# Head-aligned key chunks, chunk sums on GpSimd and one denominator round in a cross-attention and mixture-of-experts kernel

## The chip, the cores and the metric

The kernel runs on one core of a Trainium2 chip (trn2). Times are device microseconds of one launch. The kernel before was run three times: 206.07 us median, 204.39 to 206.44. Engines are called PE (TensorE, matmul), DVE (VectorE), ACT (ScalarE), Pool (GpSimd) and SP (SyncE, which here only issues transfers).

## What is computed

```python
x = x + attention(layernorm(x), ctx)       # x (4, 512, 128), ctx (4, 77, 96), 16 heads of 8
    q = (x @ wq + bq), k = (ctx @ wk + bk), v = (ctx @ wv + bv)
    scores = q k^T / sqrt(8);  attn = softmax(scores) over the 77 keys
    out = (attn v) @ wo + bo
x = x + moe(layernorm(x))                  # 16 experts of width 64, top 2, and a shared expert of 128
    logits = x @ router_w.T
    top_i = the two largest of (logits + router_bias);  weights = softmax(their values)
    out = sum over experts of weight * (silu(x gate) * (x up)) down  +  shared expert
```

## The kernel before, in words

The four batch entries ("batches" 0 to 3 below) are 512 tokens each; a step of batch b is written `kind` + b. All engines follow one hand-written list of steps, `ORDER`, expanded to `PLAN`: every engine runs through it in that order and does its own share of each step, and semaphores alone hold them together. So an instruction that waits holds up all that stands behind it on its engine. Six PSUM banks are handed out in turn to the steps; `po` and `pd` are two more banks, for the weighted values and the denominators. `pd` also takes the expert outputs (`down`).

The 16 heads are four groups (gr 0 to 3) of four. A head has 8 of the 128 rows, so a group's keys are laid block-diagonally into `k_bd`, 4 heads x 77 keys = 308 columns, by a masked multiply on Pool (`expand_k`, L327). The steps of one batch:

- `moments`, `norm`: mean and variance on DVE (L460, L463), the reciprocal root on Pool (`inverse_root`, L315 and L318, 0.23 and 1.04 us), the normalised `xn` on DVE (`normalise`, L473, four instructions a batch). `xt`: transposed on PE, split into a high part (ACT) and a low part (DVE). `q`, `place_q`: queries, laid out per group into `q_st`.
- `sq` (16 a batch): scores token by key, 128x308 (L748); DVE reduces each to four negated maxima (`row_maximum`, L544). `place_max` (L555, L556) and `max`: the maxima are transposed and put into unused rows of `q_st`, so that they are subtracted inside the second score matmul.
- `st` (12 a batch, step g is chunk j = g // 4 of group g % 4): scores key by token, one chunk of keys against 512 tokens (L760); ACT takes the exponential into `probs` (L418), a ring of 8 buffers. The 308 columns are cut into chunks of 104, 102 and 102, which don't stop at a head's border.
- `weigh` (3 a batch, one per chunk j): for each group, `probs` times `v_bd` into `po` and `probs` times `v_mask` into `pd` (L777), accumulated over the three chunks. Each fp32 matmul is two instructions in the trace, so a `weigh` is 16. The four groups have 32 columns each and run beside one another.
- `den_copy` (ACT), `den` (PE transposes, DVE reciprocal L610 and spreading L614), `inv` (transposed back), `att_t` (DVE), `wo` (L792), `x2` and the moments of the second layer norm, `midnorm`, `x2t`, `router`, `route` and `combine` (DVE chains of small instructions, L507 to L535), `comb` (transpose of the expert weights).
- `unit` (9 a batch): gate and up projection of an expert pair in three matmuls each (L670 to L672) and `spread` (L678); `down` (L694); `store`.

All input transfers but two are issued by SP in the order of L281 to L300: `ctx_sb` and `wk_sb` (97 partitions each: 96 features and a row of ones for the bias), `cst`, `bq_sb`, `wv_sb` (97), `v_mask`, then `x` of batches 1 to 3 and the rest. ACT issues `x` of batch 0 and `wq`.

Of the kernel before, what the change touches and what calls it, by code (L numbers as in the profile page):

```python
# [16 lines left out]

def build(nc, x, ctx_t, wq, bq, wk, wv, wo, bo, router_t, router_bias, up, gate, down,
# [19 lines left out]
    assert D == P and GK == KC[-1][1] and 2 * F == P and HG * HD == QUAD  # L38

    ctx = ExitStack()  # L40
    with ctx:
# [220 lines left out]
        stored_before = {b: sum(1 for s in PLAN[:PLAN.index(("weigh", b, 0))] if s[0] == "store")  # L262
# [114 lines left out]
        def _(act):  # L377
# [7 lines left out]
            for kind, b, g in PLAN:  # L385
# [25 lines left out]
                elif kind == "st":  # L411
# [4 lines left out]
                    if e >= 8:  # L416
                        act.wait_ge(pv_done, (e - 8) // G + 1)
# [477 lines left out]
```

## Time and profile before

| | before |
|---|---|
| median of 3 runs | 206.07 us |
| span of the profiled execution | 204.0 us |
| PE busy | 176.1 us (86%), 1076 instructions |
| DVE busy | 136.3 us (67%), 387 instructions |
| ACT busy | 94.2 us (46%) |
| Pool busy | 36.1 us (18%), 59 instructions |
| PE and DMA shares of the chain of waits | 76% and 8% |
| largest wait of PE | 16.6 us, for the transfer of `wk_sb`, once |

How to read it: the profile is of one execution, whose span is near the lowest of the three runs. The chain of waits is the work that ended last, followed back from the last instruction through what released each step. A matmul's duration overlaps the next one's, so the spacing of starts is the throughput. "Granted clock" is the share of full speed that PE was given.

### The profile page before, as it was taken

How to read it: one execution, taken by the hardware profiler on the slowest of the kernel's cores; microseconds unless marked ns; L12 is line 12 of the kernel's file. 1: busy time of each engine (PE TensorE's matmuls, PEld its weight loads, DVE VectorE, ACT ScalarE, POOL GpSimd, SP SyncE). 2: the span in 40 equal slices, each digit the busy share in tenths (PEclk: the TensorE clock that was granted, in tenths of full speed). 3: DMA queues.
4: the chain of work that ended last, by engine and by line, in shares of the span. 5: the costliest groups of instructions: out<-in, count | busy, mean ns of one | idle time of the engine just before them, and what ended most of it. 6: DMA issues, size and time to landing. Idle time of an engine off the chain costs nothing.

```text
span 204.0 us, 3090 instructions
## 1 busy us (share of the span) xinstructions
PE 176.1 (86%) x1076; PEld 133.3 (65%) x1076; DVE 136.3 (67%) x387; ACT 94.2 (46%) x162; POOL 36.1 (18%) x59
## 2 busy tenths in 40 slices
PE   0007698899589999999999999999999999999991
PEld 0005376744264668988955688998548888989881
DVE  0401789976956589999763399988208888753751
ACT  2002364895497473123987723169364224532220
POOL 4203594039404000160200000040000200000000
PEclk9999979999999999999999999999999999999998
DMA  2107960000000000000010000000100000010002
GB/s 73 41 26 211 216 156 2 0 3 0 2 2 3 0 0 3 0 2 0 3 51 0 0 3 0 0 2 3 53 0 3 0 0 0 3 53 0 0 0 55
DMA packets 11302, 4.94 MB, mean 24 GB/s; under 512 B 4851, under 2 KB 11189, under 8 KB 11286
## 3 DMA queue, kind: packets, MB, share of 16 engines
q1 hardware_dynamic: 10614, 4.41, 8.5%
q10 hardware_dynamic: 672, 0.33, 0.6%
q8 instruction: 9, 0.15, 0.3%
q14 instruction: 7, 0.06, 0.1%
HBM read 3.69 MB, written 1.05 MB: 23 GB/s over the span
## 4 chain that ended last, share of the span: by engine, by line
PE 76%; DVE 8%; DMA 8%; ACT 3%; issue 2%; POOL 1%; SPq 0%; DVEq 0%
PE bank L694 16%; PE bank L777 9%; PE bank L670 8%; PE bank L672 8%; PE bank L671 8%; DMA wk_sb<-in_wk 8%; PE bank L760 5%; PE bank L659 4%; PE bank L678 4%; PE bank L748 4%; DVE neg_max L544 2%; ACT q_st L409 2%; PE bank L740 2%; PE bank L792 2%; PE bank L704 2%
## 5 line engine op out<-in xcount | busy, mean ns | idle before, releaser
L445 ACT ACTIVATE silu<-bank 128x512 f32<-128x512 f32 x36 | 21.5, 598 | 50.0 <-PE bank L672 49.2
L694 PEld LDWEIGHTS bank<-wd_sb,hid 128*128 128x128 f32 x288 | 35.8, 191 | 1.7 <-issue 0.2
L694 PE MATMUL bank<-wd_sb,hid 128*128 128x128 f32 x288 | 36.5, 275 | 0.0
L544 DVE TENSOR_REDUCE neg_max<-bank 128x4 f32<-128x308 f32 x64 | 26.8, 469 | 8.0 <-PE bank L748 8.0
L493 DVE TENSOR_TENSOR hid_u<-bank,silu 128x512 f32<-128x512 f32 (+1 forms) x33 | 22.1, 670 | 13.8 <-PE bank L672 12.6
L418 ACT ACTIVATE probs<-bank 102x512 f32<-102x512 f32 (+1 forms) x48 | 25.6, 611 | 9.2 <-PE bank L760 5.9
L498 DVE TENSOR_TENSOR hid<-bank,hid_u 128x512 f32<-128x512 f32 (+1 forms) x33 | 22.3, 675 | 1.1
L315 POOL TENSOR_SCALAR var_eps<-mean_var 128x4 f32<-128x4 f32 x8 | 1.9, 243 | 106.5 <-DVE mean_var L463 106.5
L704 PE MATMUL bank<-ctx_sb,wk_sb 97*128 97x308 f32 x8 | 4.5, 721 | 16.6 <-DMA wk_sb<-in_wk 16.6
L760 PE MATMUL bank<-q_st,k_bd 128*102 128x512 f32 (+1 forms) x48 | 16.9, 424 | 0.5 <-ACT q_st L409 0.5
L670 PE MATMUL bank<-x2t_hi,wg_hi 128*128 128x512 f32 x36 | 16.4, 456 | 0.0
L748 PE MATMUL bank<-k_bd,q_st 128*128 128x308 f32 x64 | 16.0, 322 | 0.3 <-ACT q_st L381 0.3
L777 PE MATMUL bank<-probs,v_bd 102*32 102x512 f32 (+1 forms) x96 | 14.5, 603 | 0.0
L672 PE MATMUL bank<-x2t_hi,wu_lo 128*128 128x512 f32 x36 | 14.3, 398 | 0.0
L672 PE MATMUL bank<-x2t_hi,wg_lo 128*128 128x512 f32 x36 | 14.3, 397 | 0.0
L671 PE MATMUL bank<-x2t_lo,wg_hi 128*128 128x512 f32 x36 | 14.3, 396 | 0.0
L671 PE MATMUL bank<-x2t_lo,wu_hi 128*128 128x512 f32 x36 | 14.2, 395 | 0.0
L670 PE MATMUL bank<-x2t_hi,wu_hi 128*128 128x512 f32 x36 | 14.2, 394 | 0.0
L777 PE MATMUL bank<-probs,v_mask 102*32 102x512 f32 (+1 forms) x96 | 14.1, 593 | 0.0
L704 PEld LDWEIGHTS bank<-ctx_sb,wk_sb 97*128 97x128 f32 x8 | 2.4, 330 | 17.3 <-issue 17.3
L748 PEld LDWEIGHTS bank<-k_bd,q_st 128*128 128x128 f32 x64 | 11.3, 192 | 3.0 <-issue 0.8
L678 PE MATMUL bank<-comb_t,sel 128*128 128x512 f32 x32 | 12.6, 395 | 0.0
(107 smaller groups left out, 300.7 us busy)
## 6 DMA issues: line engine op xcount, KB each, us to landing
x_sb<-in_x SPq DMA_DIRECT2D x3, 256.0 KB, 5.0
out_y<-y_sb SPq DMA_DIRECT2D x3, 256.0 KB, 2.3
wg_sb<-in_gate SPq DMA_DIRECT2D x1, 512.0 KB, 4.4
wu_sb<-in_up SPq DMA_DIRECT2D x1, 512.0 KB, 4.6
wd_sb<-in_down SPq DMA_DIRECT2D x1, 512.0 KB, 4.1
x_sb<-in_x ACTq DMA_DIRECT2D x1, 256.0 KB, 5.7
out_y<-y_sb SPq DMA_DIRECT2D x2, 128.0 KB, 2.7
wk_sb<-in_wk SPq DMA_DIRECT2D x1, 194.0 KB
```

The costliest lines, as they stand in the source:

```text
L418: nc.scalar.activation(probs[0:rows, e % 8], bank("st", b, g)[0:rows, :], ACT.Exp, scale=SCALE).then_inc(exp_done, 1)
L445: nc.scalar.activation(silu[:, u % 2], bank("gate", b, g)[:], ACT.Silu).then_inc(silu_done, 1)
L493: nc.vector.tensor_tensor(hid_u[:, u % 2, tok], bank("up", n, p)[:, tok], silu[:, u % 2, tok], ALU.mult).then_inc(hid_u_done, 1)
L498: nc.vector.tensor_tensor(hid[:, u % 3, tok], bank("spread", n, p)[:, tok], hid_u[:, u % 2, tok], ALU.mult).then_inc(hid_ready, 1)
L544: nc.vector.tensor_reduce(neg_max[:, t, g * HG:(g + 1) * HG], bank("sq", b, m)[:, 0:GK].rearrange("p (h k) -> p h k", h=HG), AX.X, ALU.max ...
L670: nc.tensor.matmul(ps[:], hi[:, p], x2t_hi[:, tok], start=True, stop=False)
L671: nc.tensor.matmul(ps[:], hi[:, p], x2t_lo[:, tok], start=False, stop=False)
L672: nc.tensor.matmul(ps[:], lo[:, p], x2t_hi[:, tok], start=False, stop=True).then_inc(ready, 1)
L694: ins = nc.tensor.matmul(acc_of(n, t)[:, t * D:(t + 1) * D], hid[:, u % 3, t * P:(t + 1) * P], wd_sb[:, p], start=(p == 0 and first), stop ...
L748: nc.tensor.matmul(ps[:, 0:GK], q_st[:, b % 2, gr, t * P:(t + 1) * P], k_bd[:, gr, b], start=True, stop=True).then_inc(ready, 1)
L760: nc.tensor.matmul(ps[0:z - a, :], k_bd[:, gr, b, a:z], q_st[:, b % 2, gr], start=True, stop=True).then_inc(ready, 1)
L777: ins = nc.tensor.matmul(out_ps[q, :], lhs[:, q], probs[0:z - a, e % 8], start=(g == 0), stop=(g == NJ - 1))
```

## The change

Keys are padded from 77 to 78 and cut into three chunks of 26 keys of every head (4 x 26 = 104 columns), so that row r of every chunk belongs to the same head. The padding key repeats the last one and is closed by a new constant row: the context tables get a 98th row (98 partitions in place of 97), and `max_st` carries -32768 in one more column. Because the chunks have one mask in common, the probabilities of the three chunks can be added first: Pool does that (`sum_probs`, two adds of 104x512 for each group), and the denominators take one round of matmuls, the new step `weigh_den`, in place of one in each `weigh`. `probs` has 12 buffers, `v_bd` is made by one DVE instruction instead of three, `v_mask` is a third of its size, the row maximum reduces over two axes, and `x2t` and `comb_t` become rings of two.

```diff
-    KC = [(0, 104), (104, 206), (206, 308)]
-    NJ = len(KC)
+    NJ = SK // CK
+    KR = HG * CK
+    NPB = 12
...
-            den_copy0 max1 norm2 den0 xt2 st1 inv0 st1 q2 st1*3 wo0 st1 place_q2*2 midnorm0 place_q2
+            max1 norm2 xt2 st1 weigh_den0 den_copy0 st1 den0 q2 st1 inv0 st1*2 wo0 st1 place_q2*2 midnorm0 place_q2
...
-            st3*2 x_bo3 st3 down1 st3*2 down1 st3*3 store1 comb2 weigh3*2 den_copy3 weigh3 unit2
-            den3 unit2 down2 inv3 unit2 down2 wo3 unit2 midnorm3 down2 unit2 down2 x2t3 unit2 down2
+            st3*2 x_bo3 st3 down1 st3*2 down1 st3*3 store1 comb2 weigh3*3 unit2 weigh_den3 den_copy3 unit2
+            den3 down2 inv3 unit2 down2 wo3 unit2 midnorm3 down2 unit2 down2 x2t3 unit2 down2
...
+            def sum_probs(b, j, gr):
+                e = b * NJ * G + j * G + gr
+                pool.wait_ge(exp_done, e + 1)
+                if j == 1:
+                    if b > 0 and gr == 0:
+                        pool.wait_ge(den_done, b)
+                    nc.gpsimd.tensor_tensor(prob_sum[0:KR, gr], probs[0:KR, (e - G) % NPB], probs[0:KR, e % NPB],
+                                            ALU.add).then_inc(pair_summed, 1)
+                else:
+                    pool.wait_ge(pair_summed, b * G + gr + 1)
+                    nc.gpsimd.tensor_tensor(prob_sum[0:KR, gr], prob_sum[0:KR, gr], probs[0:KR, e % NPB],
+                                            ALU.add).then_inc(prob_summed, 1)
...
+            nc.gpsimd.memset(closed.bitcast(F32), CLOSED).then_inc(zeroed, 1)
...
+                elif kind == "st" and g >= G:
+                    sum_probs(b, g // G, g % G)
...
-                    if e >= 8:
-                        act.wait_ge(pv_done, (e - 8) // G + 1)
-                    nc.scalar.activation(probs[0:rows, e % 8], bank("st", b, g)[0:rows, :], ACT.Exp,
+                    if e >= NPB:
+                        act.wait_ge(pv_done, (e - NPB) // G + 1)
+                        n, old = divmod(e - NPB, NJ * G)
+                        if old < 2 * G:
+                            act.wait_ge(pair_summed, n * G + old % G + 1)
+                        else:
+                            act.wait_ge(prob_summed, n * G + old % G + 1)
+                    nc.scalar.activation(probs[0:KR, e % NPB], bank("st", b, g)[0:KR, :], ACT.Exp,
                                          scale=SCALE).then_inc(exp_done, 1)
...
-                                        bank("sq", b, m)[:, 0:GK].rearrange("p (h k) -> p h k", h=HG),
-                                        AX.X, ALU.max, negate=True).then_inc(max_done, 1)
+                                        bank("sq", b, m)[:, 0:GK]
+                                        .rearrange("p (j h k) -> p h j k", j=NJ, h=HG),
+                                        AX.XY, ALU.max, negate=True).then_inc(max_done, 1)
...
-                    for j, (a, z) in enumerate(KC):
-                        ins = nc.vector.tensor_tensor(v_bd[0:z - a, b, j], v_mask[0:z - a, j],
-                                                      bank("v", b, 0)[0:z - a, j * D:(j + 1) * D], ALU.mult)
-                    ins.then_inc(v_bd_ready, 1)
+                    nc.vector.tensor_tensor(
+                        v_bd[0:KR, b], bank("v", b, 0)[0:KR, 0:NJ * D].rearrange("p (j d) -> p j d", j=NJ),
+                        v_mask[0:KR].unsqueeze(1).to_broadcast([KR, NJ, D]), ALU.mult).then_inc(v_bd_ready, 1)
...
-                    for out_ps, lhs in ((po, v_bd[0:z - a, b, g]), (pd, v_mask[0:z - a, g])):
-                        for gr in range(G):
...
+                    for gr in range(G):
+                        e = b * NJ * G + g * G + gr
+                        pe.wait_ge(exp_done, e + 1)
+                        q = slice(QUAD * gr, QUAD * (gr + 1))
+                        ins = nc.tensor.matmul(po[q, :], v_bd[0:KR, b, g, q], probs[0:KR, e % NPB],
+                                               start=(g == 0), stop=(g == NJ - 1))
                     ins.then_inc(pv_done, 1)
+                elif kind == "weigh_den":
...
+                    for gr in range(G):
+                        pe.wait_ge(prob_summed, b * G + gr + 1)
+                        q = slice(QUAD * gr, QUAD * (gr + 1))
+                        ins = nc.tensor.matmul(pd[q, :], v_mask[0:KR, q], prob_sum[0:KR, gr], start=True, stop=True)
+                    ins.then_inc(den_done, 1)
...
-    ctx_t = np.ones((C + 1, B, SK), x.dtype)
-    ctx_t[:C] = y.transpose(2, 0, 1)
-    wk = np.zeros((C + 1, G, P), x.dtype)
+    ctx_t = np.zeros((C + 2, B, PK), x.dtype)
+    ctx_t[:C, :, :SK] = y.transpose(2, 0, 1)
+    ctx_t[:C, :, SK:] = ctx_t[:C, :, SK - 1:SK]
+    ctx_t[C] = 1.0
+    ctx_t[C + 1, :, SK:] = 1.0
+    wk = np.zeros((C + 2, G, P), x.dtype)
```

**Pool, batch 0.** Here is what stands on Pool between the bias add of batch 0 (`x_bo0`) and the end of the second weight split (`wu_lo`), before:

```order
L369 TENSOR_TENSOR wg_lo<-wg_sb,wg_hi 128x1152
L315 TENSOR_SCALAR var_eps<-mean_var 128x4
L318 TENSOR_TENSOR rstd<-var_eps,minus_half 128x4
L365 CAST sel<-cst 128x1024
L335 TENSOR_TENSOR x2<-x_sb,bo_sb 128x512
L373 TENSOR_TENSOR wu_lo<-wu_sb,wu_hi 128x1152
```

And now, in the changed program:

```order
L347 TENSOR_TENSOR prob_sum<-probs 104x512
L396 TENSOR_TENSOR wg_lo<-wg_sb,wg_hi 128x1152
L347 TENSOR_TENSOR prob_sum<-probs 104x512
L322 TENSOR_SCALAR var_eps<-mean_var 128x4
L325 TENSOR_TENSOR rstd<-var_eps,minus_half 128x4
L347 TENSOR_TENSOR prob_sum<-probs 104x512
L392 CAST sel<-cst 128x1024
L347 TENSOR_TENSOR prob_sum<-probs 104x512
L351 TENSOR_TENSOR prob_sum<-prob_sum,probs 104x512 x2
L357 TENSOR_TENSOR x2<-x_sb,bo_sb 128x512
L351 TENSOR_TENSOR prob_sum<-prob_sum,probs 104x512 x2
L400 TENSOR_TENSOR wu_lo<-wu_sb,wu_hi 128x1152
```

Eight adds are threaded between the weight splits and the small work. The last of them is what `weigh_den0` waits for.

**PE, from the maxima of batch 1 to `wo0`.** The names: `max_st`, `xn`, `den_sb` and `den_rep` are the sources of transposes, `q_st,k_bd` is an `st`. Before:

```order
L659 MATMUL bank5<-cst,max_st 128x128 x4
L659 MATMUL bank0<-cst,den_sb 128x128 x4
L659 MATMUL bank1<-cst,xn 128x128 x4
L760 MATMUL bank2<-q_st,k_bd 104x512
L659 MATMUL bank3<-cst,den_rep 128x128 x4
L760 MATMUL bank4<-q_st,k_bd 104x512
```

After these come the three matmuls of `q2`, three more `st` and `wo0`. And now:

```order
L696 MATMUL bank5<-cst,max_st 128x128 x4
L696 MATMUL bank0<-cst,xn 128x128 x4
L795 MATMUL bank1<-q_st,k_bd 104x512
L821 MATMUL bank7<-prob_sum,v_mask 32x512 x4
L795 MATMUL bank2<-q_st,k_bd 104x512
L696 MATMUL bank3<-cst,den_sb 128x128 x4
```

After these come `q2`, one `st`, the transposes of `den_rep`, two more `st` and `wo0`. The denominators now come out of a round (L821) that depends on Pool, and it stands behind the transposes of `xn`.

**PE, batch 3.** After the transposes of the expert weights (`comb_st`), before:

```order
L777 MATMUL bank6<-probs,v_bd 32x512 x4
L777 MATMUL bank7<-probs,v_mask 32x512 x4
L670 MATMUL bank2<-x2t_hi,wg_hi 128x512
L671 MATMUL bank2<-x2t_lo,wg_hi 128x512
L672 MATMUL bank2<-x2t_hi,wg_lo 128x512
L670 MATMUL bank3<-x2t_hi,wu_hi 128x512
L671 MATMUL bank3<-x2t_lo,wu_hi 128x512
L672 MATMUL bank3<-x2t_hi,wu_lo 128x512
L659 MATMUL bank4<-cst,den_sb 128x128 x4
```

And now:

```order
L807 MATMUL bank6<-probs,v_bd 32x512 x12
L706 MATMUL bank2<-x2t_hi,wg_hi 128x512
L707 MATMUL bank2<-x2t_lo,wg_hi 128x512
L708 MATMUL bank2<-x2t_hi,wg_lo 128x512
L706 MATMUL bank3<-x2t_hi,wu_hi 128x512
L707 MATMUL bank3<-x2t_lo,wu_hi 128x512
L708 MATMUL bank3<-x2t_hi,wu_lo 128x512
L821 MATMUL bank7<-prob_sum,v_mask 32x512 x4
```

Between the last value matmul and the denominator round stands one `unit` of six matmuls.

## Rows read from the trace of the kernel before

**Rows 1.** Windows: stretch, length, busy PE PEld DVE ACT POOL, clock, DMA share, GB/s.
```profile
74.00:100.00 26.00, 26.00 (x164) 22.99 (x163) 24.00 (x58) 9.75 (x17) 5.20 (x8) 1.00 0.01 2
```

**Rows 2.** Timeline of SP: start us, us, the issue of a transfer.
```profile
1.13 0.70 SPq L282 DMA_DIRECT2D wk_sb<-in_wk  x1
1.88 6.00 SPq L283 DMA_DIRECT2D cst<-in_consts  x1
15.38 2.36 SPq L288 DMA_DIRECT2D x_sb<-in_x  x3
```

**Rows 3.** Windows of the start, same columns.
```profile
2.00:3.00 1.00, 0.00 (x0) 0.00 (x0) 0.00 (x0) 1.00 (x1) 0.63 (x1) 1.00 0.88 256
...
4.00:5.00 1.00, 0.00 (x0) 0.00 (x0) 0.00 (x0) 0.00 (x0) 0.00 (x0) 1.00 0.07 24
```

**Rows 4.** Timeline of the start; brackets: idle before, and releaser.
```profile
6.40 0.87 DVE L460 BATCH_NORM_STATS2 stats<-x_sb 128x6 f32<-128x128 f32 x4 [6.40 <-DMA x_sb<-in_x]
8.29 1.04 POOL L318 TENSOR_TENSOR rstd<-var_eps,minus_half 128x4 f32<-128x4 f32 x1
...
16.64 3.42 PE L704 MATMUL bank<-ctx_sb,wk_sb 97*128 97x308 f32 x6 [16.64 <-DMA wk_sb<-in_wk]
...
22.39 0.69 DVE L480 TENSOR_TENSOR xt_lo<-bank,xt_hi 128x512 fp32r<-128x512 f32 x1
```

**Rows 5.** Timeline of PE: one `weigh` of batch 1 and the next step.
```profile
62.30 1.07 PE L777 MATMUL bank<-probs,v_bd 104*32 104x512 f32 x8
...
64.16 0.48 PE L760 MATMUL bank<-q_st,k_bd 128*102 128x512 f32 x1
```

**Rows 6.** Timeline of ACT: the first exponentials of batch 0.
```profile
40.58 2.60 ACT L418 ACTIVATE probs<-bank 104x512 f32<-104x512 f32 x5
```

**Rows 7.** Timeline of Pool in batch 0's stretch.
```profile
48.24 1.04 POOL L365 CAST sel<-cst 128x1024 fp32r<-128x1024 f32 x1
49.25 1.28 POOL L335 TENSOR_TENSOR x<-x_sb,bo_sb 128x512 f32<-128x512 f32 x1
50.83 2.61 POOL L373 TENSOR_TENSOR wu_lo<-wu_sb,wu_hi 128x1152 fp32r<-128x1152 f32 x1 [0.30 <-ACT wu_hi L438]
```

**Rows 8.** Timeline of DVE: the same instructions beside Pool's and alone.
```profile
49.34 1.22 DVE L636 TENSOR_TENSOR rw_st<-rw_sb,rw_st 128x16 fp32r<-128x16 f32 x1
51.76 1.73 DVE L555 CAST max_st<-neg_max 128x64 fp32r<-128x64 f32 x1
88.29 2.08 DVE L473 TENSOR_SCALAR xn<-x,mean_var,rstd 128x128 f32<-128x128 f32 x4
...
134.53 1.11 DVE L473 TENSOR_SCALAR xn<-x,mean_var,rstd 128x128 f32<-128x128 f32 x4
```

**Rows 9.** Timeline of Pool: the key expansion beside the 88.29 row.
```profile
87.33 2.70 POOL L327 TENSOR_TENSOR k_bd<-k_st,cst 128x308 fp32r<-128x308 f32 x4
```

**Rows 10.** Timeline of PE: `wo0`, `x2t0`, `comb0`.
```profile
59.39 1.13 PE L792 MATMUL bank<-wo_sb,att_t 128*128 128x128 f32 x8
66.18 0.66 PE L659 MATMUL bank<-cst,xn 128*128 128x128 f32 x4 [0.47 <-DVE xn L473]
73.95 0.66 PE L659 MATMUL bank<-cst,comb_st 128*128 128x128 f32 x4
```

**Rows 11.** Timeline of batch 2: exponentials, end of the expert weights, `comb1`.
```profile
101.66 3.52 ACT L418 ACTIVATE probs<-bank 104x512 f32<-104x512 f32 x7
108.31 0.22 DVE L535 TENSOR_TENSOR comb_st<-combine,comb_st 128x64 fp32r<-128x64 f32 x1
109.71 0.66 PE L659 MATMUL bank<-cst,comb_st 128*128 128x128 f32 x4
```

**Rows 12.** Timeline of batch 3: exponentials (second half), `comb2`, `den3`.
```profile
141.79 2.08 ACT L418 ACTIVATE probs<-bank 102x512 f32<-102x512 f32 x4
144.17 0.60 PE L659 MATMUL bank<-cst,comb_st 128*128 128x128 f32 x4
152.50 0.60 PE L659 MATMUL bank<-cst,den_sb 128*128 128x128 f32 x4
```

More of the change, by code:

```diff
@@ L15 @@
 EPS = 1e-5
+CLOSED = -32768.0
 def build(nc, x, ctx_t, wq, bq, wk, wv, wo, bo, router_t, router_bias, up, gate, down,
@@ L37, in build @@
     SCALE = float(HD) ** -0.5
-    assert D == P and GK == KC[-1][1] and 2 * F == P and HG * HD == QUAD
+    assert D == P and SK == NJ * CK and KR <= P and 2 * F == P and HG * HD == QUAD
     ctx = ExitStack()
@@ L261, in build @@
                           for n in range(B)}
-        stored_before = {b: sum(1 for s in PLAN[:PLAN.index(("weigh", b, 0))] if s[0] == "store")
+        stored_before = {b: sum(1 for s in PLAN[:PLAN.index(("weigh_den", b, 0))] if s[0] == "store")
                          for b in range(B)}
@@ L432, in _ @@
                 elif kind == "comb":
-                    copy_bank(comb_t[:, b * S:(b + 1) * S], "comb", b, 0, done=comb_t_ready)
+                    if b >= 2:
+                        act.wait_ge(*filled_by("spread", b - 2, NP))
+                    copy_bank(comb_t[:, b % 2], "comb", b, 0, done=comb_t_ready)
                 elif kind == "split_gate":
@@ L678, in gate_up @@
                     nc.tensor.matmul(ps[:], sel[:, 2 * p - 2:2 * p].rearrange("p e f -> p (e f)"),
-                                     comb_t[:, tok], start=True, stop=True).then_inc(ready, 1)
+                                     comb_t[:, n % 2], start=True, stop=True).then_inc(ready, 1)
             def down_proj(n, p):
@@ L715, in _ @@
                         pe.wait_ge(ld["wv"], 16)
-                    for j, (a, z) in enumerate(KC):
-                        ins = nc.tensor.matmul(ps[0:z - a, j * D:(j + 1) * D],
-                                               ctx_rep[:, b].rearrange("c h k -> c (h k)")[:, a:z], wv_sb[:],
+                    for j in range(NJ):
+                        ins = nc.tensor.matmul(ps[0:KR, j * D:(j + 1) * D],
+                                               ctx_rep[:, b, j].rearrange("c h k -> c (h k)"), wv_sb[:],
                                                start=True, stop=True)
@@ L856 @@
             else:
-                wk[C, g, here] = 1.0
-    wv = np.concatenate([a["wv"], a["bv"][None]], 0)
+                wk[C, g, here.start:here.start + 2 * HG] = 1.0
+                wk[C + 1, g, here.start + 2 * HG] = 1.0
+    wv = np.concatenate([a["wv"], a["bv"][None], np.zeros((1, D), x.dtype)], 0)
     row = np.arange(P)
@@ L867 @@
             k_mask[own, g, h] = ((row % QUAD) % HG == h)[own] & ((row % QUAD) < 2 * HG)[own]
-    v_mask = np.zeros((P, len(chunks), D), x.dtype)
-    for j, (lo, hi) in enumerate(chunks):
-        for r in range(hi - lo):
-            v_mask[r, j] = (np.arange(D) % QUAD) // HD == (lo + r) // SK
+            k_mask[QUAD * g + 2 * HG, g, h] = 1.0
+    v_mask = np.zeros((P, D), x.dtype)
+    for r in range(HG * CK):
+        v_mask[r] = (np.arange(D) % QUAD) // HD == r // CK
     pair_rows = np.zeros((P, E), x.dtype)
```

82 lines of the change are left out of this document (45 added, 37 removed).

## The prediction

> **What bounds the kernel now.** I read the page first: PE is busy 86% of the span. The windows then show where the other 14% lie: almost all before 74 us. The five windows from 74 us to 199 us show PE busy for their whole length, like the first of them [rows 1], so there a microsecond of PE work, or a wait of PE, is a microsecond of the end. Three stretches are different. (a) The start: PE does nothing until the transfer of `wk_sb` lands at 16.64 us [rows 4]. (b) 28 to 54 us: DVE (64 row maxima in all, 32 of them here) and the middle norm chain set the pace, PE has holes. (c) 54 to 74 us: PE is nearly full, but `x2t0` waits for `xn` [rows 10], which waits for Pool's reciprocal root. Pool is idle most of the time, which is why work can be given to it at all; the question is what waits for Pool and what Pool holds up.
>
> **Part 1, the tables of 97 rows become 98.** While `ctx_sb` and `wk_sb` are under way, the DMA share is 0.07, about one of 16 engines, at 24 GB/s; a microsecond in which the 128-row `x` moves shows 0.88 and 256 GB/s [rows 3]. The two tables are 311 KB; at 24 GB/s that is 13 us, and `wk_sb` was issued at 1.13 and landed at 16.6 [rows 2, 4]. So a 97-row transfer goes through one engine. 97 is prime; the transfers that spread have 128 rows, which 16 divides. I read this as equal shares of rows, and 98 rows can be cut into 14. Two more things hang on it: the issue of `cst` took 6.00 us, right behind the two tables, and `x` of batches 1 to 3 was issued only at 15.38 [rows 2]. The Trainium skill ("DMA: Bandwidth & Descriptors", how many engines a copy uses) says the same as a rule: the largest number up to 16 that divides the partition counts, so 1 for 97 and 14 for 98; the trace agrees for 97, and no run here shows 98 yet.
>
> What is then late next? `xn` of batch 0 depends on `x`, which lands at 6.40, and on Pool's root at 8.29 to 9.33 [rows 4]; its four instructions take 1.11 [rows 8], so it ends at 10.6. Behind it on DVE stand three `k_st` subtractions (0.46 apart) and the moments of batch 1 (1.27), so `xt_lo` could start at 13.2 instead of 22.39 [rows 4]: 9.2 us. `x` of batch 0 shared its one slow engine with `ctx_sb`; without that it should land up to 2 us earlier. Bounds: 0 (98 rows behave as 97) and 11.2. I take 10.5. All that follows up to 41 us shifts with it, since it is a chain of DVE and PE that has no other transfer to wait for.
>
> **Part 2, PE work.** A `weigh` with both targets takes 64.16 - 62.30 = 1.86 us, half is 0.93 [rows 5]. Twelve halves go, four rounds come: 8 x 0.93 = 7.4 us less PE work. Longer scores (312 for 308 columns), one `v_bd` instruction for three, 104 rows for 102: under 0.5 us together, taken as 0. The two-axis maximum isn't in the trace; nearest is L544 itself at 0.47, I take no difference; were it 10% dearer, 32 of them in stretch (b) would cost 1.5.
>
> **Part 3, what Pool gets.** 32 adds of 104x512. Nearest row: the 128x512 add of `x_sb` and `bo_sb`, 1.28 [rows 7]; I take 1.27 from start to start. Bounds 1.2 and 1.4. Eight adds are 10.2 us a batch, while twelve exponentials come every 0.5 us [rows 6, 11]: Pool is always behind ACT, and the denominators are ready about 10.2 us after the fifth exponential.
>
> *Batch 0* (times of the trace of before; the shift of part 1 comes off at the end). Fifth exponential done at 43.2 [rows 6]. On Pool then: 8 adds 10.2, both roots' pair 1.3, `wg_lo` 2.6 (as `wu_lo`), `sel` 1.0, `x` plus `bo` 1.3 [rows 7]: 59.6. `weigh_den0` waits for it and ends at 60.5. Then copy 0.65, transposes 0.5, reciprocal 0.55, spreading 0.45 (behind `wu_lo`, so 0.2 more), `q2` and transposes, `inv_t` 0.6 behind two ACT items, `att_t` 0.7: `wo0` at 65.5, against 59.4 [rows 10]: +6.1. PE is in order, so it waits.
>
> **Part 4, what Pool holds up on DVE.** `xn` took 1.11 alone and 2.08 beside four key expansions [rows 8, 9]: each of its instructions came through at the end of one of Pool's. The cast of `max_st` started at 51.76 and ended at 53.49, when `wu_lo` ended, and a 16-column add of two SBUF operands took 1.22 beside the 1.28 of `x_bo` [rows 7, 8]. So such a DVE instruction waits for Pool's current one, and beside a train of adds each costs up to 1.28. Reductions and products that read PSUM kept their length. The Trainium skill ("SBUF — State Buffer", on the shared port pair) gives this as an exclusive lock: casts, `tensor_scalar` and two-SBUF-input `tensor_tensor` contend, `tensor_reduce` never. By the two rows on small instructions alone the sum below is the same. The rule speaks against this change, and it names which of the small instructions of `route` and `combine` count.
>
> After `wo0`: x2, moments, root as before give 3.5 + 1.0, so `rstd` at 70.0. Pool then has adds g5 to g8 ready; four `xn` cost four adds, one of them perhaps half: 4.5 instead of 2.1 before. `x2t0` at 74.7 against 66.18: +8.5. PE's own work ends at 70.8, it waits 3.9. The chain to `comb0` (router, ten small DVE instructions) meets the last adds at two places, +1.7, and saves 0.93 of a `weigh`: `comb0` is +9.3. The round of batch 1 is not waited for: +0.9. **Batches 0 and 1: +10.2.**
>
> *Batch 2.* Fifth exponential ends at 104.2 [rows 11], and adds run from there. Seven of the small instructions from the cast of the indices to the last subtraction of `comb_st` read SBUF twice or cast; each waits for one add, until the seven adds that have data are over: 104.2 + 8.9 = 113.1, `comb_st` at 113.6 instead of 108.5 [rows 11]. `comb1` would be reached at 109.0 (one half `weigh` saved, `xt_lo` late) and stands at 113.6 against 109.7: +3.9. The third `weigh` saves 0.93, the round costs it. **+3.9.**
>
> *Batch 3.* Fifth exponential 142.4 [rows 12]. Nine Pool adds (x plus bo is between them): 153.9. `comb2` is held to 149.1 by the same chain (144.17 before), then 2.8 of `weigh` and 1.5 of `unit` reach 153.8: `weigh_den3` ends at 154.8, where before PE was at 152.50 [rows 12]. **+2.3**, and 0.5 for the denominators' chain, which has one `unit` less in front. The 12 buffers free ACT's wait of before, but this gain is inside the Pool wait.
>
> **Sum.** 204.0 - 10.5 + 10.2 + 3.9 + 2.3 + 0.5 = 210.4 us of span. The median of the runs shown lies 2.1 above the span: 212.5. Own range: errors of Pool's price (32 x 0.1, three quarters on the path), of part 1 (-0.7 to +2) and of ties at the lock (+-3) give 206.5 to 218.
>
> **Rivals.**
>
> 1. *Pool's adds don't hold DVE up* (DVE comes first, or slips in between: Pool waits on semaphores between adds, which the key expansions did not). Then `x2t0` is +5.0, batches 0 and 1 +5.0, batch 2 -1.9, batch 3 +2.8: 204.0 - 10.5 + 5.9 = 199.4, reported 201.5. For it: only two rows show small instructions. Against: the `xn` rows. It decides faster as soon as the holds cost under 6 us instead of 11. Half of them: 207. Chance of this side 0.27.
> 2. *98 rows go through one engine too*, or the 6-us issues stay for another reason: no shift or a small one, 212.5 + 8 to 10.5 = 222. For it: nothing here shows 98 rows. Chance 0.08.
> 3. *The round is not late, PE is the bound, all PE work saved counts* and the start too: 206.1 - 10.5 - 7.4 = 188. Against: Pool's sum in batch 0 leaves no way to have the adds before 59. Chance 0.03.
>
> **Numbers.** My forecast has 0.62. 80% are held by 200 to 218: it leaves out rivals 2 and 3 and the ends. Under 1% of change can't be told from none in this kernel. Slower by over 1% (above 208.1): 0.60; within: 0.15; faster: 0.25.
>
> **What would show it.** Part 1: first PE instruction at 5 to 6 us, `xt_lo` at 11 to 13.5, the `cst` issue under 1 us. Part 2: L807 0.93 per `weigh`. Part 3: Pool adds 1.2 to 1.3 long, back to back in four trains; PE waiting at L821 in batches 0 and 3, not in 1 and 2. Part 4: `xn` of the middle norm of batch 0 at 4 to 5 us for four; the small instructions at up to 1.3 us each in batches 2 and 3; PE waiting at the `comb_st` transposes. Wrong if adds cost 0.8 or less, if small DVE instructions stay at 0.2 beside adds, or if the first matmul is still at 16 us.

## The result and the profile after

The changed kernel takes 226.71 us (median of 4 runs, 225.69 to 227.68), the one before 205.81 beside it: a ratio of 1.103 (95% interval 1.097 to 1.108). Slower, as forecast, but by 21 us and not by 6, and above the range of 200 to 218. Its profiled execution took 225.69 us and spans 223.9: a launch takes about 2 us more than its span, so the profile of before, with its 204.0 us of span, is of an execution near the median and not near the lowest time (204.39). Two of the four executions of one version below ("Pool writes only") were in a slower state and are left out of its median and ratio; its profile is of one of the two.

| | before | after |
|---|---|---|
| span | 204.0 us | 223.9 us |
| PE busy | 176.1 us (86%), 1076 instructions | 182.0 us (81%), 1012 |
| DVE busy | 136.3 us (67%) | 160.8 us (72%) |
| Pool busy | 36.1 us (18%), 59 | 76.1 us (34%), 92 |
| first matmul | 16.64 us | 5.47 us |

PE runs 64 instructions fewer and is busy 5.9 us longer. The page's row of the granted clock, of the kernel after, in 40 slices of 5.6 us:

```profile
PEclk9999999855995699999995899999958999999999
```

A 5 is a slice at 1.2 GHz, a 9 one at 2.4 or close to it. Windows of the kernel after (columns as in [rows 1]; the clock is the third figure from the end) show what goes ahead of the low stretches:

```profile
40.00:44.00 4.00, 0.66 (x4) 0.42 (x4) 4.00 (x3) 1.76 (x3) 4.00 (x5) 0.86 0.00 0
44.00:48.00 4.00, 0.00 (x0) 0.00 (x0) 4.00 (x3) 0.59 (x1) 4.00 (x4) 0.50 0.00 0
48.00:52.00 4.00, 1.84 (x9) 1.20 (x13) 2.16 (x2) 0.69 (x2) 2.02 (x1) 0.50 0.00 0
52.00:56.00 4.00, 3.97 (x15) 1.83 (x8) 1.19 (x2) 1.59 (x3) 0.00 (x0) 0.50 0.01 2
...
68.00:76.00 8.00, 7.09 (x26) 4.63 (x27) 3.92 (x19) 2.21 (x5) 3.62 (x4) 0.50 0.00 0
```

PE stands still from 42 to 50 us while DVE and Pool are "busy" without a hole. After that it runs at half the clock, on to 56 us, although it is full from 52; and again from 68 to 76, behind a standstill of 4.2 us. PE's longest waits in the kernel after (total us, times, longest):

```profile
PE bank L696 <- DVE xn L510: 12.2, 2, 8.0
PE bank L696 <- DVE comb_st L572: 11.2, 3, 5.7
PE bank L740 <- DMA wk_sb<-in_wk: 5.5, 1, 5.5
PE bank L696 <- DVE max_st L594: 3.5, 1, 3.5
```

Three of the four are waits for DVE; before, the transfer stood first with 16.6 us. No row of the whole list names `weigh_den` (L821). The start, timeline after, answering to [rows 2, 4]:

```profile
1.61 0.37 SPq L290 DMA_DIRECT2D cst<-in_consts  x1
...
4.63 0.87 DVE L497 BATCH_NORM_STATS2 stats<-x_sb 128x6 f32<-128x128 f32 x4 [4.63 <-DMA x_sb<-in_x]
...
5.47 3.46 PE L740 MATMUL bank<-ctx_sb,wk_sb 98*128 98x312 f32 x6 [5.47 <-DMA wk_sb<-in_wk]
```

And the stretch where most is lost, Pool and then DVE, timelines of the kernel after, answering to [rows 7, 8]:

```profile
40.10 1.26 POOL L347 TENSOR_TENSOR prob_sum<-probs 104x512 f32<-104x512 f32 x1
41.32 2.48 POOL L351 TENSOR_TENSOR prob_sum<-prob_sum,probs 104x512 f32<-104x512 f32 x2
43.76 1.26 POOL L357 TENSOR_TENSOR x<-x_sb,bo_sb 128x512 f32<-128x512 f32 x1
44.98 2.48 POOL L351 TENSOR_TENSOR prob_sum<-prob_sum,probs 104x512 f32<-104x512 f32 x2
47.41 2.61 POOL L400 TENSOR_TENSOR wu_lo<-wu_sb,wu_hi 128x1152 fp32r<-128x1152 f32 x1
```

```profile
39.23 2.20 DVE L594 TENSOR_TENSOR max_st<-neg_max,max_st 128x64 fp32r<-128x64 f32 x1
41.36 8.74 DVE L510 TENSOR_SCALAR xn<-x_sb,mean_var,rstd 128x128 f32<-128x128 f32 x4
...
63.89 4.96 DVE L510 TENSOR_SCALAR xn<-x,mean_var,rstd 128x128 f32<-128x128 f32 x4 [1.48 <-POOL rstd L325]
```

The four `xn` of the third norm (`norm2`) last until Pool's whole train, the 2.61 us of `wu_lo` included, is over: 8.74 us where they take 1.11 alone [rows 8]. The same instructions by length, as shortest/median/longest in ns:

```profile
L510 DVE TENSOR_SCALAR xn<-x_sb,mean_var,rstd x16: 339/544/3734, 7.7 to 109.5; 128x128 f32<-128x128 f32 x16
```

The longest, 3.73 us, is the second of the four in `norm2`. That is the length of three Pool instructions (two adds of 1.24 and `x_bo` of 1.26), and not "the end of Pool's current one"; the other three took one Pool instruction each, the last of them `wu_lo`. In the middle norm, at 63.89, the four took what was forecast.

### The profile page after: what moved, and what is told of

Same layout as the page of the kernel before. It is cut to its first block, busy times and chain, and to the rows that moved or that the text cites. A ratio compares the mean times of both kernels' runs of the same rounds, so it can differ in the third digit from the quotient of the medians.

```text
span 223.9 us, 3007 instructions
## 1 busy us (share of the span) xinstructions
PE 182.0 (81%) x1012; PEld 134.6 (60%) x1012; DVE 160.8 (72%) x379; ACT 94.6 (42%) x162; POOL 76.1 (34%) x92
## 3 DMA queue, kind: packets, MB, share of 16 engines
HBM read 3.56 MB, written 1.05 MB: 21 GB/s over the span
## 4 chain that ended last, share of the span: by engine, by line
PE 60%; DVE 25%; ACT 5%; issue 3%; POOL 3%; DMA 2%; DVEq 0%; ACTq 0%; POOLq 0%
PE bank L730 12%; PE bank L706 8%; PE bank L708 7%; PE bank L707 7%; DVE xn L510 6%; PE bank L696 5%; PE bank L807 4%; PE bank L714 3%; PE bank L784 3%; PE bank L821 2%; ACT q_st L437 2%; PE bank L795 2%; DMA x_sb<-in_x 2%; PE bank L835 2%; DVE top_w L566 2%
## 5 line engine op out<-in xcount | busy, mean ns | idle before, releaser
L581 DVE TENSOR_REDUCE neg_max<-bank 128x4 f32<-128x312 f32 x64 | 27.2, 471 | 8.5 <-PE bank L784 8.4
L347 POOL TENSOR_TENSOR prob_sum<-probs 104x512 f32<-104x512 f32 x16 | 20.2, 1278 | 32.8 <-ACT probs L450 32.8
L450 ACT ACTIVATE probs<-bank 104x512 f32<-104x512 f32 x48 | 25.6, 620 | 6.6 <-PE bank L795 6.4
L351 POOL TENSOR_TENSOR prob_sum<-prob_sum,probs 104x512 f32<-104x512 f32 x16 | 19.9, 1266 | 7.1 <-ACT probs L450 7.1
L795 PE MATMUL bank<-q_st,k_bd 128*104 128x512 f32 x48 | 19.0, 460 | 0.9 <-ACT q_st L437 0.6
L784 PE MATMUL bank<-k_bd,q_st 128*128 128x312 f32 x64 | 17.1, 331 | 0.1
L696 PE MATMUL bank<-cst,xn 128*128 128x128 f32 x32 | 6.3, 333 | 12.2 <-DVE xn L510 12.2
L807 PE MATMUL bank<-probs,v_bd 104*32 104x512 f32 x96 | 15.8, 725 | 0.0
L510 DVE TENSOR_SCALAR xn<-x_sb,mean_var,rstd 128x128 f32<-128x128 f32 x16 | 13.8, 923 | 1.3 <-POOL rstd L325 1.3
L708 PE MATMUL bank<-x2t_hi,wu_lo 128*128 128x512 f32 x36 | 14.3, 397 | 0.0
```

The costliest lines, as they stand in the source:

```text
L450: nc.scalar.activation(probs[0:KR, e % NPB], bank("st", b, g)[0:KR, :], ACT.Exp, scale=SCALE).then_inc(exp_done, 1)
L510: ins = nc.vector.tensor_scalar(xn[:, which, t], src[:, n, t], mean_var[:, which, t, 0:1], rstd[:, which, t:t + 1], ALU.subtract, ALU.mult)
L581: nc.vector.tensor_reduce(neg_max[:, t, g * HG:(g + 1) * HG], bank("sq", b, m)[:, 0:GK] .rearrange("p (j h k) -> p h j k", j=NJ, h=HG), AX ...
L708: nc.tensor.matmul(ps[:], lo[:, p], x2t_hi[:, n % 2], start=False, stop=True).then_inc(ready, 1)
L784: nc.tensor.matmul(ps[:, 0:GK], q_st[:, b % 2, gr, t * P:(t + 1) * P], k_bd[:, gr, b], start=True, stop=True).then_inc(ready, 1)
L795: nc.tensor.matmul(ps[0:KR, :], k_bd[:, gr, b, j * KR:(j + 1) * KR], q_st[:, b % 2, gr], start=True, stop=True).then_inc(ready, 1)
```

## The experiments

All are timed beside the kernel before. Ratios are to it.

### Part 1 by itself: 98, 101 and 112 rows

```diff
-    ctx_t = np.ones((C + 1, B, SK), x.dtype)
+    ctx_t = np.zeros((C + 2, B, SK), x.dtype)  
     ctx_t[:C] = y.transpose(2, 0, 1)
+    ctx_t[C] = 1.0
-    wk = np.zeros((C + 1, G, P), x.dtype)
+    wk = np.zeros((C + 2, G, P), x.dtype)
```

The rows added to the kernel before (to `ctx_t`, `wk` and `wv`) are zero; for 101 and 112 rows the 2 reads 5 and 16. Expected of 98 rows:

> The kernel before with one more row of zeros in the three tables of 97 rows, nothing else. If 98 rows are spread over the DMA engines and 97 are not, the first matmul starts at 5.5 us as in the changed kernel instead of 16.6, xt_lo of batch 0 starts at 11.5 instead of 22.4, and nothing later takes it back: 10.9 us less, 195 us. Rival: the early start comes from the smaller v_mask or the other changed transfers: then no change, 206 us.

Measured: 194.22 us (193.62 to 194.75), ratio 0.946 (0.940 to 0.951). One row of zeros in three tables is worth 11.2 us (the kernel before took 205.39 beside it). Expected of 101 rows:

> The kernel before with 101 rows (a prime) instead of 97 in the three tables. If the number of engines is that of equal shares, one engine again, the first matmul at 17.3 us (101/97 of the transfer) and 206 us. Rival: any table over 97 rows is spread: 194 us.

Measured: 205.93 us, ratio 1.001 (0.997 to 1.005). And of 112 rows:

> The same with 112 rows (16 x 7). Equal shares: all 16 engines, as fast as 98 rows within 0.5%: 194 us. Rival: more bytes cost more than the spread gives: 197 us.

Measured: 194.09 us, ratio 0.943 (0.939 to 0.948). Timelines of SP and PE, first with 98 rows, then with 101:

```profile
1.61 0.37 SPq L283 DMA_DIRECT2D cst<-in_consts  x1
...
5.65 3.42 PE L704 MATMUL bank<-ctx_sb,wk_sb 98*128 98x308 f32 x6 [5.65 <-DMA wk_sb<-in_wk]
```

```profile
1.89 7.02 SPq L283 DMA_DIRECT2D cst<-in_consts  x1
...
17.72 1.36 PE L704 MATMUL bank<-ctx_sb,wk_sb 101*128 101x308 f32 x2 [17.72 <-DMA wk_sb<-in_wk]
```

With 101 rows the first matmul comes 1.1 us later than with 97, with 112 rows at 5.63 us, as with 98. So it isn't the size of the table. The runs fit a rule of divisors: 97 and 101 are prime, 98 = 14 x 7, 112 = 16 x 7. They don't exclude that an even number of rows is enough, since both counts that land early are even and both that land late are odd. The Trainium skill ("DMA: Bandwidth & Descriptors", "Why a DMA increments its semaphore by 16 and not by 1") gives the divisor as the rule: a copy runs on the largest number of engines up to 16 that divides the row counts on both sides. All four row counts of this case agree with it. The issue of `cst` takes 6 to 7 us exactly where the two tables crawl.

### Without Pool's adds

```diff
-                elif kind == "st" and g >= G:
-                    sum_probs(b, g // G, g % G)
...
+                    for out_ps, lhs in ((po, v_bd[0:KR, b, g]), (pd, v_mask[0:KR])):
+                        for gr in range(G):
```

All else of the change stays; `ORDER` is that of before.

> The changed kernel without the adds on Pool: the denominators are again taken in each weigh (with the one common mask), in the order of steps of the kernel before. Padded keys, aligned chunks, 12 buffers, two-axis maximum, 98 rows stay. If the adds are the whole loss, this is about as fast as the kernel before with 98 rows: 194 us (195 less some for one v_bd instruction and ACT's freed wait). Rival: the padded layout (two-axis maximum, chunk order in the key expansion) costs time itself: 200 us or more.

Measured: 193.45 us (192.66 to 194.35), ratio 0.943 (0.937 to 0.949), 33.3 us under the changed kernel. So part 1 is worth all that both versions gain, the rest of the change without the adds is worth 0 to 1 us, and the adds with their round cost 33. The page of this version, to set beside after's, and its longest wait of PE but for the start:

```profile
PE 175.1 (92%) x1076; PEld 132.6 (70%) x1076; DVE 135.9 (71%) x379; ACT 94.3 (49%) x162; POOL 36.6 (19%) x60
...
PE bank L689 <- DVE max_st L587: 2.2, 1, 2.2
```

A ledger of the spans (223.9 - 190.8 = 33.1): PE's waits for `xn`, `comb_st`, `max_st`, `att_t` and `den_rep` are 29.2 us after (12.2 + 11.2 + 3.5 + 1.4 + 0.9) and 3.0 here: 26.2. PE is busy 6.9 us longer (182.0 - 175.1) on 7.4 us less work (8 halves of 0.93): 14.3 us of slower work and 7.4 saved. 26.2 + 6.9 = 33.1. What is left of PE's idle time is 12.7 us in both (223.9 - 182.0 - 29.2, and 190.8 - 175.1 - 3.0), so the ledger closes.

### Are the sums late, or do the adds hold DVE up?

```diff
-                        pe.wait_ge(prob_summed, b * G + gr + 1)
+                        pe.wait_ge(exp_done, e + 1)
...
-                        ins = nc.tensor.matmul(pd[q, :], v_mask[0:KR, q], prob_sum[0:KR, gr], start=True, stop=True)
+                        ins = nc.tensor.matmul(pd[q, :], v_mask[0:KR, q], probs[0:KR, e % NPB], start=True, stop=True)
```

Two waits, one of ACT and one of Pool, are added to keep the buffers safe; they aren't shown.

> The changed kernel with all adds on Pool, but the denominator round reads the probabilities of the last chunk instead of the sums (so the denominators leave out two chunks): PE never waits for Pool's sums, while Pool is as busy. If the loss comes from DVE being held by Pool's adds, nearly all of it stays: 220 us, with xn of batch 2 at 7 to 9 us for four. Rival: the loss comes from the late sums: 195 us.

Measured: 227.47 us (two runs), ratio 1.107 (1.099 to 1.115): nothing is gained when nobody waits for the sums. Its waits:

```profile
PE bank L698 <- DVE xn L512: 11.8, 2, 7.6
PE bank L698 <- DVE comb_st L574: 10.3, 3, 5.7
```

The lateness of the denominators, +6.1 of the prediction's sum, is no cost of its own: PE's queue has `xt2` ahead of `weigh_den0`, and `xt2` already waits longer, for `xn`.

### Adds of 16 columns

Pool's instructions all run, but each add covers 16 of 512 columns; the rest of `prob_sum` is a constant.

```diff
-nc.gpsimd.tensor_tensor(prob_sum[0:KR, gr], probs[0:KR, (e - G) % NPB], ...
+nc.gpsimd.tensor_tensor(prob_sum[0:KR, gr, 0:16], probs[0:KR, (e - G) % NPB, 0:16], ...
```

> The changed kernel with every add cut to the first 16 of 512 columns (the rest of the sums is a constant, so the denominators are left out in the main): as many Pool instructions and semaphores, 0.2 us each instead of 1.27. If a hold lasts as long as Pool's instruction, the holds and PE's waits vanish and PE work saved counts: about 190 us. Rival: it is the number of handovers between Pool and DVE: over 205 us.

Measured: 200.26 us (two runs), ratio 0.975 (0.968 to 0.981). 10 us more than expected, and this is where the mechanism showed itself. Timelines of Pool and DVE of this version:

```profile
39.37 0.22 POOL L347 TENSOR_TENSOR prob_sum<-probs 104x16 f32<-104x16 f32 x1
39.55 0.40 POOL L351 TENSOR_TENSOR prob_sum<-prob_sum,probs 104x16 f32<-104x16 f32 x2
39.90 1.26 POOL L357 TENSOR_TENSOR x<-x_sb,bo_sb 128x512 f32<-128x512 f32 x1
41.12 0.40 POOL L351 TENSOR_TENSOR prob_sum<-prob_sum,probs 104x16 f32<-104x16 f32 x2
41.48 2.61 POOL L401 TENSOR_TENSOR wu_lo<-wu_sb,wu_hi 128x1152 fp32r<-128x1152 f32 x1
```

```profile
39.49 4.68 DVE L595 TENSOR_TENSOR max_st<-neg_max,max_st 128x64 fp32r<-128x64 f32 x1
```

One DVE instruction that takes 0.23 us alone sits through seven of Pool's, of any length, and gets in when Pool has nothing left. The length of the adds is still most of the loss: short ones give back 26.5 of the 33.3 us. But 6.8 us stay, with hardly more work on Pool than in the version without adds (45.0 us busy against 36.6), and 4.6 us of PE's waits are now for this `max_st` alone (2.2 there).

### A gap between Pool's instructions

```diff
+            own = []
+            def alone():
+                if own:
+                    pool.wait_ge(*own[-1])
...
+                    alone()
                     nc.gpsimd.tensor_tensor(prob_sum[0:KR, gr], ...).then_inc(pair_summed, 1)
+                    own.append((pair_summed, b * G + gr + 1))
```

`x_bo`, `sel` and `wu_lo` get the same wait.

> The changed kernel, with one more wait on Pool ahead of each of its adds, of `x_bo`, of `sel` and of `wu_lo`: for the end of Pool's own instruction before it. No work changes; Pool only can't start one instruction before the last has ended. Theory A (a DVE instruction that needs the pair is passed over when Pool's next instruction is already standing right behind the current one, with no gap between them): now it gets in at the first end, so the four `xn` of the third norm fall from 8.74 us to 4.5 to 5.5, the second `max_st` instruction from 2.20 to 1.2 or less, and the time to 221 to 223, a part of it back in the clock. Theory B (how many Pool instructions it sits through has nothing to do with the gap): `xn` stays at 8 to 9 us and the time at 226 to 229, since Pool's train can only be longer. Rival C (the waits between Pool's instructions cost more than they give): Pool's adds start 1.35 us or more apart and the time is above 229.

Measured: 218.2 us (216.92 to 219.06), ratio 1.062 (1.054 to 1.069): 8.5 us faster than the changed kernel, though Pool's train is longer (its second adds start 1.46 apart, not 1.24). Timelines of this version:

```profile
42.67 1.29 POOL L360 TENSOR_TENSOR prob_sum<-prob_sum,probs 104x512 f32<-104x512 f32 x1 [0.17 <-POOL prob_sum L354]
44.13 1.27 POOL L360 TENSOR_TENSOR prob_sum<-prob_sum,probs 104x512 f32<-104x512 f32 x1 [0.17 <-POOL prob_sum L360]
...
50.15 2.61 POOL L415 TENSOR_TENSOR wu_lo<-wu_sb,wu_hi 128x1152 fp32r<-128x1152 f32 x1
```

```profile
40.02 1.09 DVE L609 TENSOR_TENSOR max_st<-neg_max,max_st 128x64 fp32r<-128x64 f32 x1
41.04 3.00 DVE L525 TENSOR_SCALAR xn<-x_sb,mean_var,rstd 128x128 f32<-128x128 f32 x4
...
62.16 3.02 DVE L525 TENSOR_SCALAR xn<-x,mean_var,rstd 128x128 f32<-128x128 f32 x4 [1.47 <-POOL rstd L331]
```

Theory A holds, and more strongly than expected: with 0.17 us between Pool's instructions DVE gets in at each gap, and the four `xn` take 3.00 us instead of 8.74. Two of them go by for each Pool instruction: one that waits for its end and one of 0.34 us behind it. In the middle norm, where one `xn` per Pool instruction got in without a gap (4.96 us), it is 3.02 us too.

The ledger shows the gap's price. PE's five waits for DVE are 14.7 us (29.2 before the gaps), and 1.2 us of waiting for `prob_sum` at `weigh_den` are new: 13.3 us less. But PE is busy 187.8 us, 5.8 more, and 13.3 - 5.8 = 7.5 is the difference of the spans (223.9 - 216.4). Of the 5.8, 3.7 lie in the round of batch 0: the sums come one at a time, so the four groups no longer run beside one another, and the round takes from 45.57 to 51.98 us instead of 1.94. The half clock stays as well: it is 0.50 from 44 to 52 us, and 0.921 over the span (0.916 without gaps).

### Pool writes only

```diff
-nc.gpsimd.tensor_tensor(prob_sum[0:KR, gr], probs[0:KR, (e - G) % NPB], probs[0:KR, e % NPB], ALU.add)
+nc.gpsimd.memset(prob_sum[0:KR, gr % 2], 1.0)
```

> The changed kernel with each add replaced by a memset on Pool of about the same length (104x1380 into a scratch tile, estimated 1.28 us from the 0.95 us of the 128x1024 memset), so that Pool writes SBUF and doesn't read it; the denominators are read from the last chunk's probabilities alone, so two chunks are left out of them. `x_bo`, `sel` and `wu_lo` still read. Theory A (a DVE instruction with two SBUF inputs waits only for a Pool instruction that reads SBUF; casts and the one-input `xn` wait for any): the third norm's `xn` stay at 8 to 9 us and the second norm's at 4.5 to 5, but the two-input instructions of the router chains fall from 1.2 us to 0.1 to 0.3, so PE's waits for `comb_st` in batches 2 and 3 (4.3 and 5.7 us) shrink by half or more: 219 to 222. Theory B (any Pool instruction holds any such DVE instruction): all as after, 226 to 228. Theory C (only Pool's reads hold): all holds but those by `x_bo`, `sel`, `wu_lo` go, `xn` of the second norm 1.1 us, 195 to 200.

Measured: 212.06 us (211.34 and 212.77), ratio 1.032 (1.024 to 1.040), 7 us under the expected 219 to 222. The memsets took 1.25 us. Beside the four of batch 2 (113.3 to 118.1) stand these DVE instructions:

```profile
115.89 1.05 DVE L568 TENSOR_SCALAR gap_sum<-gap_exp 128x4 f32<-128x4 f32 x1
...
117.19 0.16 DVE L570 TENSOR_TENSOR top_w<-gap_exp,top_w 128x4 f32<-128x4 f32 x1
117.39 0.29 DVE L572 TENSOR_TENSOR picked<-picked,top_w 128x128 f32<-128x128 f32 x1
117.71 0.22 DVE L574 TENSOR_TENSOR combine<-picked 128x64 f32<-128x64 f32 x1
```

The last three in the kernel after, beside adds:

```profile
116.15 0.98 DVE L566 TENSOR_TENSOR top_w<-gap_exp,top_w 128x4 f32<-128x4 f32 x1
117.16 1.31 DVE L568 TENSOR_TENSOR picked<-picked,top_w 128x128 f32<-128x128 f32 x1
118.51 1.17 DVE L570 TENSOR_TENSOR combine<-picked 128x64 f32<-128x64 f32 x1
```

A `tensor_scalar` is still held (1.05), and the `xn` took 9.93 and 6.57 us, longer than beside adds. PE's waits for `comb_st` fell from 11.2 to 3.5 us. So a DVE instruction with two SBUF inputs is held by a Pool instruction that reads SBUF and, but for one row (`combine` of batch 3, 1.23), not by one that only writes; a cast or a `tensor_scalar` by both. The Trainium skill ("SBUF — State Buffer", "Who interferes with whom") draws this line, and the trace agrees but for that row.

### What the clock costs

97 matmuls without use (their result is overwritten) ahead of the six places where PE stands still:

```diff
+                if (kind, b) == ("xt", 2):
+                    fill(pd, 28)
+                if (kind, b) == ("x2t", 0):
+                    fill(pd, 15)
```

> The changed kernel with dummy matmuls on PE (operands and an accumulator bank that nothing else needs then, results unread) put ahead of its six longest waits: 12 and 28 before the maxima and xn of batch 2, 15 before x2t0, 4, 16 and 22 before the expert weights of batches 0, 1, 2, about as long as each wait. Nothing is computed otherwise. If PE runs at half clock because it had stood still, the clock stays at 1.0 after the waits and the time falls by the half-speed excess, about 9 us (25 us at 0.5 with PE busy some 20): 217 us. Rival: the low clock has another cause, or the work after the waits is not what bounds: 224 us or more.

Measured: 218.57 us (217.26 to 220.16), ratio 1.060 (1.055 to 1.066), 8.1 under the changed kernel. Windows of this version:

```profile
44.00:48.00 4.00, 4.00 (x19) 3.27 (x19) 4.00 (x2) 2.36 (x4) 4.00 (x4) 1.00 0.00 0
48.00:52.00 4.00, 2.36 (x11) 1.62 (x9) 4.00 (x3) 0.00 (x0) 4.00 (x3) 1.00 0.00 0
...
68.00:76.00 8.00, 7.13 (x44) 4.06 (x44) 6.11 (x22) 3.83 (x6) 6.17 (x6) 1.00 0.00 0
```

DVE is held as before (`xn` 8.88 us), PE does more instructions, and the time falls: the half clock behind the standstills costs at least 8.1 us together. No dummy outran its wait: in each of the six places 0.5 to 1.8 us of waiting are left. The 97 take 23.6 of PE's 197.8 busy us, so the kernel's own work takes 174.2, 7.8 less than after. The other 6.5 us of the ledger's 14.3 aren't explained by this run. The Trainium skill ("TensorE: Matmul & The Clock Gate", "Part 1: The HAM clock gate") calls the low clock the resting state that activity lifts; the windows of after and of this version agree.

### The adds on DVE

`sum_probs` moved from Pool's program to DVE's, at the same steps.

```diff
-                    nc.gpsimd.tensor_tensor(prob_sum[0:KR, gr], ...
+                    nc.vector.tensor_tensor(prob_sum[0:KR, gr], ...
```

> The changed kernel with the 32 adds on DVE instead of Pool, at the same places of the list of steps. No holds between the two engines; DVE has 32 x 0.69 = 22 us more, 8 to 11 us of it in the stretches where DVE sets the pace (batches 0 and 1), and each add waits for its exponential in order. PE saves 7.4 us. Theory of the holds: far below the changed kernel, 195 us (190 to 200). Rival: the adds cost about the same wherever they stand: over 210 us.

Measured: 211.44 us (210.54 to 213.2), ratio 1.026 (1.021 to 1.031). That is 16 us over the expected 195. It is 15.3 us under the changed kernel, so the adds don't cost the same wherever they stand, though the time lies in the rival's range (over 210). An add takes 0.68 us there, but not these two (timeline of DVE):

```profile
34.02 2.74 DVE L577 TENSOR_TENSOR prob_sum<-probs 104x512 f32<-104x512 f32 x1 [0.85 <-ACT probs L434]
...
45.34 2.98 DVE L581 TENSOR_TENSOR prob_sum<-prob_sum,probs 104x512 f32<-104x512 f32 x1
```

Each sits through one of Pool's 2.6 us splits. Adds of batch 0 also wait for their exponentials (0.67 and 0.85 us ahead of the first two), with the row maxima of batch 1 behind them. `max_st` is ready at 49.2 us, at 43.0 in the version without adds, and the clock is 0.50 to 0.57 from 48 to 56 us. That batch 0 is where DVE has no room is read from this trace, and no run tests it.

### Two attempts at a faster version

First, in the version without adds (there the cast of `max_st` took 1.75 us beside `wu_lo`), the split is moved:

```diff
-            place_max1 weigh0 split_up0
-            den_copy0 max1 norm2 den0 xt2
+            place_max1 weigh0
+            den_copy0 max1 norm2 split_up0 den0 xt2
```

> The version with 98 rows and the denominators in each `weigh` (193.45 us), with one step moved: `split_up0` (Pool's 2.61 us `wu_lo`, and ACT's `wu_hi`) from ahead of `max1` to behind `norm2`. There the cast of `max_st` took 1.75 us because `wu_lo` ran, and PE waited 2.2 us for `max_st`. Theory (a Pool instruction put behind the DVE work that needs the pair costs nothing): the cast falls to 0.2, PE's wait to under 0.7, 191.5 to 192.3. Rival (the wait is passed on: `wu_lo` then meets `xn` or the middle norm, or the rooted chain is late elsewhere): 193 to 194.

Measured: 192.74 us (192.12 to 193.14), ratio 0.938 (0.932 to 0.943). The cast took 0.20 us, as forecast, but only 0.7 of the expected 1.2 to 2 us came, and the intervals of the two versions overlap, so not even that is sure. ACT's half of the step now stands ahead of `xt_hi`, for which PE waits (0.8 us without the move), and the clock from 44 to 52 us is 0.79 and 0.78:

```profile
PE bank L755 <- ACT xt_hi L406: 2.0, 1, 2.0
```

Then, with that step moved, the sums and the round in batches 2 and 3 only, on DVE, in batch 2 behind `combine`:

```diff
+                elif (kind, b) == ("weigh", 2) and g > 0:
+                    for gr in range(G):
+                        sum_probs(b, g, gr)
+                elif (kind, b) == ("st", 3) and g >= G:
+                    sum_probs(b, g // G, g % G)
```

> The same with the moved step, and in batches 2 and 3 only the chunk sums and the round of denominators as in the changed kernel, with the adds on DVE (0.68 us each) and, in batch 2, only behind `combine`: at the second and third `weigh`. PE work falls by 2 x 1.86 us. Theory (DVE has room there: 14.6 of 20 us busy from 100 to 120, 19.2 of 30 from 120 to 150): 2 to 3.5 us faster than the version with the moved step alone, 188.5 to 190. Rival (the adds make the row maxima of batch 3 late, as they did in batch 0 where they ran on DVE): no gain or a loss, 192 to 196.

Measured: 192.45 us (192.23 to 192.86), ratio 0.937 (0.932 to 0.942), the same as without the sums. All adds took 0.68 us, none was held. But DVE is busy 23.9 of the 30 us from 120 to 150 (19.1 without), and PE, busy for all 30 before, has 1.2 us of holes (windows):

```profile
120.00:150.00 30.00, 28.77 (x190) 22.20 (x189) 23.90 (x73) 17.28 (x30) 2.81 (x5) 1.00 0.03 10
```

From 80 to 150 us the holes are 1.8 us; the other 1.6 us of the 3.7 saved weren't traced. With its sums on Pool the round costs, and with them on DVE, as in these two attempts, it gained nothing.

## Why the prediction missed

- **Part 1** (-10.5): right. By itself it measures 11.2 us. The first matmul came at 5.47 us ("5 to 6"), the `cst` issue took 0.37, `xt_lo` came at 11.5; `xt_lo` moved by 10.9 us.
- **Part 2** (-7.4 of PE work): the work went, as instructions. The time of PE's work did not: the sum took all of it at 2.4 GHz, and nothing in it asked what a standstill of 4 to 8 us does to the clock. Measured at 8.1 us or more. This term was put at nothing without a reason.
- **Part 3**: an add took 1.27 us, as taken, and the last sum of batch 0 was done at 47.5 (48.7 forecast, 59.6 less 10.9). But "`weigh_den0` waits for it" was wrong: PE never waited there, in batch 0 or 3. `xt2` in front of it waited longer. Only with the gaps does that wait appear (1.2 us). So the +6.1 at `wo0` came out of a wait that never was.
- **Part 4**, the step that failed: "such a DVE instruction waits for Pool's current one", at most 1.28 us. That held where it had been seen, and in the middle norm (4.96 us for four `xn`, 4.5 forecast) and in most of the router chains (1.1 to 1.3 each). Where Pool's instructions stand ready without a gap, DVE is passed over: 3.73 us for one `xn`, 2.20 for one of `max_st`, 2.42 for `top_w`, 4.68 in the version with short adds. And the prediction never asked what DVE does to `norm2`, whose four `xn` fall inside batch 0's train. Their 8.74 us are 7.6 more than alone. By the prediction's own rule they would have taken about 5 (4.96 in the middle norm), so half of the 7.6 us is the rule at a place where it wasn't applied, and the other half, 3.8, is the rule being wrong.

`wo0` stands at 59.24: less 59.39 [rows 10], plus the 10.9 of part 1, that is +10.8 where +6.1 was forecast. In place of +8.5 at `x2t0` and +9.3 at `comb0`, they stand at 68.91 and 79.94: less 66.18 and 73.95, plus 10.9, +13.6 and +16.9. `comb1` is at +22.4 (121.18 less 109.71, forecast +14.1), `comb2` at +31.1 (164.34 less 144.17; forecast +19.0, the +14.1 and 4.9 more). So 7.6 of the 14 us were missed ahead of `comb0`, 0.7 up to `comb1` and 3.8 up to `comb2`; the end of batch 3 then gave 1.8 us less back than forecast. The gap's run gives back 8.5 us and the filler's 8.1. No run has both; the gap's left the clock where it was (0.921 against 0.916), so they aren't the same 8 us.

Rival 1 (DVE not held, 201.5) is out by the same rows, rival 2 by 98 rows, rival 3 by the waits. The direction is right, and DVE being held is what made it so: without adds the same kernel is 12 us faster than before. But the sum owed it to luck in part. Without the +6.1 of the late sums it gives 212.5 - 6.1 = 206.4, no change. Two figures don't follow from the prediction's own terms: the upper errors of its own range add up to 7.4 us, so to 219.9 and not 218, and by its 201.5 and 11 us of holds it decides faster below 4.6 us of holds, not 6.

What stays open: why DVE gets in at the end of one Pool instruction in some back-to-back trains (batch 2 after, one DVE instruction per add) and not in others (`norm2`). The gap's run shows that a gap is enough, not what decides without one. Open too are a row count that is even but has no larger divisor up to 16, and the 6.5 us of slower PE work that the filler's run leaves.

## What to carry to other kernels

Before work is moved to an idle Pool, list every small DVE instruction with an SBUF source that falls beside it, and price each at one Pool instruction at least and at Pool's whole back-to-back train at worst. If the work must be there, leave a gap between Pool's instructions; here that gave back 8.5 of 33.3 us, and taking the adds away gave back all of it. Take the cost of every long standstill of PE twice: once as the wait, and once as work at half the clock behind it. And give a transferred table a row count with a large divisor up to 16, as 98 and 112 had here and 97 and 101 had not: one row of zeros brought 5.4%, more than all the rest that was tried.

## What was not expected of the hardware

- A DVE instruction can sit through seven Pool instructions (4.68 us for 0.23 us of work), five of them shorter than 0.25 us; 0.17 us between Pool's instructions ends it (8.74 to 3.00 us).
- The time for which Pool holds a DVE instruction up counts as busy: DVE's row of after reads 160.8 us, of which some 25 (160.8 - 135.9 of the version without adds) are waits. A full DVE beside a full Pool and an empty PE, as in 44 to 48 us, is the sign.
- More PE work made the kernel faster: 97 useless matmuls gave 8.1 us back.
